# Row sums of a windowed attention: halo exponentials added on VectorE, one ones-multiplication on TensorE

### What does this kernel compute?

```python
def local_attn(x, Wqkv, Wout):          # H = 8 heads, DH = 64, W = 64
    b, n, _ = x.shape
    nw = n // W
    qkv = x @ Wqkv.T
    q, k, v = jnp.split(qkv, 3, axis=-1)
    ...
    q, k, v = map(towin, (q, k, v))
    ...
    ke, ve = (expand(k), expand(v))     # previous, own and next window
    sim = jnp.einsum('bhnid,bhnjd->bhnij', q, ke) * SCALE
    ...
    attn = jax.nn.softmax(sim, axis=-1)
    o = jnp.einsum('bhnij,bhnjd->bhnid', attn, ve)
    o = o.transpose(0, 2, 3, 1, 4).reshape(b, n, H * DH)
    return o @ Wout.T
```

### What does the change do?

VectorE adds the halo's exponentials to the tile's own, into a new tile `SUMP` of two buffers, in the step in which the exponentials are taken. For the first and the last tile, whose halo is one window, the other 64 columns are copied. TensorE multiplies `SUMP` with the ones, once for each head, where it multiplied the own part and the halo part of `PX` separately before. A new semaphore, `summed`, leads from VectorE to TensorE and to ScalarE, which must not overwrite `PX` before it was read.

```diff
@@ ScalarE, the exponentials
                             act.wait_ge(sem["pv"], after(b + off, PAIRS, r - 4))
+                            act.wait_ge(sem["summed"], after(b + off, PAIRS, r - 4))
                             act.activation(PX[:, r % 4, :, :], pB[:, :, 0:256], ACT.Exp, scale=UE[:, 0:1]).then_inc(sem["exp"], 1)
@@ VectorE, in each step
                         lows(n, b, u, p)
+                        r, off = shifted(p, LB)
+                        if held(n, off):
+                            t = r // J
+                            dve.wait_ge(sem["exp"], after(b + off, PAIRS, r))
+                            dve.wait_ge(sem["pv"], after(b + off, PAIRS, r - 2))
+                            z0, z1 = (0 if t else 64), (P if t < TT - 1 else 64)
+                            if t == 0:
+                                dve.tensor_copy(SUMP[:, r % 2, :, 0:z0], PX[:, r % 4, :, 0:z0])
+                            if t == TT - 1:
+                                dve.tensor_copy(SUMP[:, r % 2, :, z1:P], PX[:, r % 4, :, z1:P])
+                            dve.tensor_tensor(SUMP[:, r % 2, :, z0:z1], PX[:, r % 4, :, z0:z1], PX[:, r % 4, :, P + z0:P + z1], ALU.add).then_inc(sem["summed"], 1)
                         r, off = shifted(p, LP + LT)
@@ TensorE, in each step, after the products with V
-                            z0, z1 = (0 if t else 64), (P if t < TT - 1 else 64)
+                            pe.wait_ge(sem["summed"], after(b + off, PAIRS, r))
                             for v in range(2):
-                                pe.matmul(bank[DH * v:DH * v + DH, 256 + o:256 + o + P], ONES[:, :], PX[:, r % 4, v, 0:P], start=True, stop=False, skip_group_check=True)
-                            for v in range(2):
-                                last = pe.matmul(bank[DH * v:DH * v + DH, 256 + o + z0:256 + o + z1], ONES[:, :], PX[:, r % 4, v, P + z0:P + z1],
-                                                 start=False, stop=True, skip_group_check=True)
+                                last = pe.matmul(bank[DH * v:DH * v + DH, 256 + o:256 + o + P], ONES[:, :], SUMP[:, r % 2, v, :], start=True, stop=True, skip_group_check=True)
                             last.then_inc(sem["pv"], 1)
```

More of the change, by code:

```diff
@@ L434, in phase_local @@
                  "qfull", "qhigh", "qlo", "kfull", "khigh", "klo", "vfull", "vout", "mstep", "mready", "mfull", "mcopy",
-                 "sa", "max", "sb", "exp", "pv", "logs", "inverse", "outT", "othigh", "otlo", "ofull", "y", "out0", "out1", "go"]
+                 "sa", "max", "sb", "exp", "summed", "pv", "logs", "inverse", "outT", "othigh", "otlo", "ofull", "y", "out0", "out1", "go"]
         sem = open_phase(nc, used, ["b_" + n for n in names])
@@ L458, in phase_local @@
         PX, OTS, RB, ONES = sb("px", [P, 4, 2, 256]), sb("ots", [P, 2, 2, CT * P], f16), sb("rb", [P, 256]), sb("ones", [P, WIN])
+        SUMP = sb("sump", [P, 2, 2, P])
         MX, M3, MT = sb("mx", [P, 2, H]), sb("m3", [P, 2, 2, WIN], bf16), sb("mt", [P, 2, P], bf16)
```

### What did one profiled run look like?

How to read it: one execution, slowest core, us unless ns; L and a number is a source line. 1 busy time by engine, 2 the same in 40 slices (tenths; PEclk the granted TensorE clock), 3 DMA queues, 4 the chain that set the end, 5 groups by cost and what they waited for, 6 DMA issues and landing times. The chain is left out here.

```text
span 3480.4 us, 74547 instructions
## 1 busy us (share of the span) xinstructions
PE 2854.5 (82%) x28460; PEld 1558.5 (45%) x28460; DVE 1795.6 (52%) x4069; ACT 1277.1 (37%) x2906; POOL 638.2 (18%) x392
## 2 busy tenths in 40 slices
PE   4777753999999759579999994698989847999998
PEld 2443421555555424234454542355655533444443
DVE  4677657555553278243333423565656546454443
ACT  3455531333334345323333331244444423222221
POOL 4454430011010034210111103011111121001000
PEclk9899876999999979779999996799999978999999
DMA  4424221111111034312211112433334230111111
GB/s 149 110 73 121 73 41 64 44 58 51 62 39 51 29 144 146 117 37 85 68 61 56 55 61 81 131 99 88 102 87 117 63 99 25 37 49 60 36 36 37
DMA packets 123457, 255.86 MB, mean 74 GB/s; under 512 B 15328, under 2 KB 53344, under 8 KB 114096
## 3 DMA queue, kind: packets, MB, share of 16 engines
q1 hardware_dynamic: 115968, 222.10, 20.6%
q0 software_dynamic: 6016, 20.98, 2.6%
q10 hardware_dynamic: 1152, 8.39, 0.7%
HBM read 167.18 MB, written 71.40 MB: 69 GB/s over the span
## 5 line engine op out<-in xcount | busy, mean ns | idle before, releaser
L2186 DVE CUSTOM_DVE_ANT_0 c_junk<-c_pa,c_maskf 128x384 bf16<-128x384 f32 (+2 forms) x512 | 217.8, 455 | 227.8 <-PE c_pa L2286 222.3
L2032 ACT ACTIVATE c_px<-c_pb,c_ue 128x768 f32<-128x768 f32 (+2 forms) x256 | 189.7, 741 | 286.1 <-PE c_pb L2270 285.3
L2756 PE MATMUL d_ps<-d_xs,d_wfs 128*128 128x512 f16 x1024 | 247.2, 385 | 11.0 <-DVE d_bfs L2633 5.1
L2770 PE MATMUL d_ps<-d_wps,d_hs 128*128 128x512 f16 x1024 | 246.9, 381 | 2.8 <-DVE second_room L2708 1.7
L2534 ACT ACTIVATE d_hf<-d_ps,d_bfc,d_fsc 128x512 f32<-128x512 f32 x128 | 99.4, 777 | 398.9 <-PE d_ps L2757 398.9
L236 ACT ACTIVATE a_pr<-a_ps,a_nm 128x128 f32<-128x128 f32 x512 | 182.1, 373 | 166.5 <-DVE a_nm L290 144.9
L2687 DVE TENSOR_SCALAR d_hs<-d_hf,d_hsc 128x512 f16<-128x512 f32 x128 | 66.9, 523 | 290.1 <-ACT d_hf L2534 289.3
L778 DVE TENSOR_REDUCE b_mx<-b_pa 128x2 f32<-128x384 f32 x128 | 71.3, 557 | 238.7 <-PE b_pa L866 238.6
L829 PE MATMUL b_pw<-b_xs,b_ws 128*128 128x512 f16 x768 | 182.1, 389 | 10.9 <-DVE b_qs L755 7.5
L2266 PE MATMUL c_pb<-c_qs,c_ks 98*128 98x128 f16 x1152 | 132.4, 222 | 56.2 <-ACT c_px L2032 38.2
L1630 DVE TENSOR_REDUCE h_mx<-h_pa 128x2 f32<-128x1024 f32 x64 | 78.4, 1225 | 181.4 <-PE h_pa L1729 181.4
(11 more groups left out here) (483 smaller groups left out, 6637.4 us busy)
## 6 DMA issues: line engine op xcount, KB each, us to landing
room<-s_x SPq DMA_DIRECT2D x25, 1024.0 KB, 6.2
second_room<-s_x SPq DMA_DIRECT2D x16, 1024.0 KB, 5.8
c_qs<-c_qhl SPq DMA_DIRECT2D x192, 64.0 KB, 2.1
a_xc<-in_x_th SPq DMA_DIRECT2D x9, 1024.0 KB, 4.8
room<-s_xr SPq DMA_DIRECT2D x9, 1024.0 KB, 9.4
d_x<-s_x SPq DMA_DIRECT2D x9, 1024.0 KB, 5.4
a_v<-in_v_th SPq DMA_DIRECT2D x8, 1024.0 KB, 5.5
a_kh<-in_kT_th SPq DMA_DIRECT2D x32, 256.0 KB, 7.7
```

Source lines behind the costliest of these rows:

```text
L2032: act.activation(PX[:, r % 4, :, 0:w], pB[:, :, 0:w], ACT.Exp, scale=UE[:, 0:1]).then_inc(sem["exp"], 1)
L2186: dve.tensor_tensor_reduce(out=JUNK[:, (2 * p + e) % 4, 0:w].unsqueeze(1), in0=pA[e][:, 0:w].unsqueeze(1), in1=MASKF[:, 3 * P - w:].unsque ...
L2756: pe.matmul(w[:, :], WFS[:, c, P * f:P * f + P], XS[:, u, v, c, :], start=c + v == 0, stop=False)
L2770: pe.matmul(pO[t][:, :], HS[:, v, g % NH, P * t:P * t + P], WPS[:, g, :], start=g + v == 0, stop=False, skip_group_check=True)
```

### What were the times without the change?

| what | value |
|---|---|
| time, median of 3 (lowest to highest) | 3474.19 us (3472.84 to 3482.71) |
| the profiled execution: its time, its span | 3482.01 us, 3480.4 us |
| TensorE busy, share of the span | 2854.5 us, 82% |
| VectorE busy | 1795.6 us, 52% |
| ScalarE busy | 1277.1 us, 37% |
| local attention's exponentials (line 584) | 128, 688 ns each |
| multiplications with the ones there (lines 925 and 927) | 512 and 512, median 275 and 247 ns |
| mean granted TensorE clock | 0.924 of full speed |

### Did it help?

Faster: a run takes 0.64% less time than it did.

Over 18 executions of each kernel the median went from 3480.06 to 3457.23 us, a ratio of 0.9936 with a 95% interval of 0.9924 to 0.9948: about 22 us less, between 18 and 26. That the forecast time lies within 2 us of the measured one is in part luck: the kernel before came out 6 us above the median of 3 that the sum started from, and the gain about 7 us above the 15.

The account below looks back on a forecast made before the run. TensorE was taken to bound local attention, busy 542.05 of 563.10 us. Eight sequences at 1.98 us give 15.8 us, less 1 us for stray waits: 3474 - 15 = 3459 us, range 3448 to 3473.

Parts of the forecast that it names:

- the median of 3 that the sum started from: Whole kernel before the change: the starting time of the forecast sum, 3474 us.
- the 15: Local attention: the forecast total gain, 15.8 us over eight sequences with 1 us taken off, subtracted from 3474 us.
- A wide pair costs 0.22 us and a narrow one 0.11 us: TensorE in local attention: the removed multiplication pair saves 0.22 us with both neighbours, 0.11 us with one.
- Four crowded steps of sixteen return nothing: Local attention: in two wide and two narrow steps per sequence TensorE awaits VectorE's splits; an earlier end only lengthens that wait.
- VectorE's additions are free: VectorE in local attention: one more 256-element addition per step, 0.35 to 0.42 us, behind the splits, should not reach the path.
- The strongest way to the other side: Crowded steps: VectorE awaits the exponential and splits late, 0.4 us each, 13 us, giving 3487 us; slower overall given 0.07.
- 8 x 1.98 = 15.8 us: Local attention: 6 x 0.22 + 6 x 0.11 = 1.98 us saved per sequence, 15.8 us over eight.
- stray waits: Deduction from the forecast gain for stray waits: 1 us.

### Why was the prediction right about the mechanism, and short in size?

A step is one tile of 128 queries with one pair of heads, 16 to a sequence; it is wide where the tile has both neighbouring windows and narrow where it has one. Crowded are the four steps of a sequence in which TensorE waits for VectorE to split a projection's input into high and low halves. The phase is local attention from its first to its last exponential.

The main cause of the gain: TensorE, busy 542 of local attention's 563 us, does one pair of single-precision multiplications by the ones less in each of 128 steps. With that pair removed and nothing put in its place the phase took 545.65 us; with the additions as well, 545.94 us; before, 563.07 us. That is 17.1 of the 22 us measured for the kernel; about 1 us of it is an idle gap of TensorE that went along, told below.

- **A wide pair costs 0.22 us and a narrow one 0.11 us.** Right. The price was taken from the distance between starts and not from the durations of 0.28 and 0.39 us, which overlap. A wide step went from 4.46 to 4.24 us, and the six free narrow ones of a sequence fell by 0.68 us against 0.66 forecast.
- **Four crowded steps of sixteen return nothing, since TensorE waits there for VectorE's splits.** Right in six of the eight sequences. There they kept their length (5.94 and 5.94 us), the waits for the splits grew from 12.4 to 16.4 us, and with both pairs put back in these steps alone the phase took 546.11 us and the waits were again 12.4 us. In the seventh sequence TensorE does not wait for splits in these four steps; they returned 0.18 us of 0.66, the rest going to a longer wait for a copy of ScalarE (0.47 to 0.69 us) and to one for VectorE (0.26 us) that was not there before. Counting every step would have given 64 x 0.22 + 64 x 0.11 = 21.1 us. That number lies near the 22 us measured for the whole kernel, and it would still have been the wrong account of them: the steps show 17.1.
- **VectorE's additions are free, since they come behind the splits and ahead of idle time.** Right. They were put at 0.35 to 0.42 us; a wide one took a median of 0.42 us, a narrow one with its copy 0.33 us. With the additions kept and TensorE's saving taken back the phase took 563.36 us, against 563.07. The place matters, and the share of idle time does not: moved ahead of the splits, the same additions made the kernel 3497.55 us, 0.5% slower than before the change. The strongest way to the other side that the prediction named was a late start of the splits. In the changed kernel it did not come about; where the order on VectorE forced it, it cost 38.1 us in the phase.
- **The step that missed is the size of the total, 15 us.** It was the sum 8 x 1.98 = 15.8 us, less 1 us for stray waits. The phase fell by 17.1 us. Six sequences together fell by 11.75 us where 6 x 1.98 = 11.9 us were due, so stray waits took 0.1 us there. The third and the eighth are not like the others. The third went from 82.93 to 80.17 us, 2.76 us less, with 1.29 of it in two steps around a stretch in which the granted clock is 0.81 (812 to 830 us). The pair that goes away costs 0.43 us between starts there, as the first two rows below show, and idle gaps of TensorE for which the profile names no releaser shrank from 5.02 to 4.87 us. The eighth, which has no successor to project, fell by 2.62 us, 1.22 of it in one step: the third row, of the kernel before, stands behind 1.02 us of such idle time, and the changed kernel has none at this place. The kernel with the additions and all four multiplications has it too (1.30 us), the three others do not; why is open. Around it, waits for a small copy of ScalarE took some of the gain back (four of them, 2.2 us in all, 1.4 before). A sum that takes one sequence of the loop times eight leaves such sequences out.

```profile
823.72 0.64 PE L925 MATMUL b_po<-b_px,b_ones 128*64 128x128 f32 x4
824.15 0.64 PE L927 MATMUL b_po<-b_px,b_ones 128*64 128x128 f32 x4
...
1183.46 0.39 PE L921 MATMUL b_po<-b_px,second_room 128*64 128x64 f32 x5 [1.02 <-issue]
```

- **Some 5 us, 1 to 9 by the interval, lie outside local attention, and their cause is open.** Nothing in the sum stood for them. The profiles show that the other phases differ from run to run by as much: the first multiplication of window attention's scores to the last took 584.2 us before and 578.8 us after, and in the four experiments 582.2, 586.1, 582.1 and 574.9 us, in no relation to the edits. The changed kernel, the one without the additions and the one with the pairs back in the crowded steps came out 23, 24 and 26 us below the kernel before by their medians, while the phase fell by 17 us in each. So it may be more than chance. But in the profiled executions what lies outside the phase took 2917.3 us before, 2912.9 us in the changed kernel and 2911.1 us in the kernel with the additions and all four multiplications, which saves nothing in the phase and came out 2 us below the kernel before; and no run separates the one from the other.

### What carries over to other kernels?

Work taken off the engine that bounds a phase pays in the steps in which that engine does not wait, and is swallowed by the wait in the others: price it from distances between starts, step by step, and count the steps. Work moved to the other engine is free only behind what the bounding engine waits for in the same step; an engine at 60% busy loses a whole gain if the new instruction, and the wait in front of it, stand one place too early. Before multiplying one iteration's saving by the number of iterations, look at the first, the last and the slow-clock ones, and at idle gaps that belong to one iteration only.

### What did the runs show of the hardware that was not expected?

An operation of VectorE that reads two operands in SBUF can take more than twice its time beside one of GpSimd. With the additions ahead of the splits, the split (a subtraction that leaves the low half of a projection's input) took 1.52 instead of 0.69 us in 6 of the 32 times; the one shown starts at 931.33 us, 0.24 us after GpSimd's subtraction of 1.22 us. In the changed kernel the same happens to 5 of the 128 additions (over 0.8 us each), where it costs nothing. Here with GpSimd's row above it and VectorE's below:

```profile
917.43 1.16 POOL L551 TENSOR_TENSOR b_ots<-b_t,b_ots 128x512 f16<-128x512 f32 x1 [8.47 <-ACT b_ots L600]
```

```profile
917.50 1.25 DVE L793 TENSOR_TENSOR b_sump<-b_px 128x128 f32<-128x128 f32 x1
918.66 0.99 DVE L661 TENSOR_SCALAR second_room<-second_room,b_mv,b_rd 128x512 f32<-128x512 f32 x2
```

This addition of 128 elements, which takes 0.28 us elsewhere, ends at 918.75 us, 0.16 us after GpSimd's subtraction, so it stood still while that ran. The Trainium skill, SBUF — State Buffer, section "SBUF: two separate sides", says that VectorE and GpSimd share one pair of ports under an exclusive lock: an operation of VectorE with two inputs in SBUF and one of GpSimd that reads SBUF exclude each other, and the later one waits to the end of the first. By that rule, the trace agrees in both places: the addition ends 0.16 us and the split 0.54 us after GpSimd's operation. Not every row fits the order of starts: in the kernel before, a scaling of 512 elements on VectorE took 1.51 us beside GpSimd's subtraction (its median is 0.54 us), though its recorded start, 997.91 us, is 0.07 us ahead of GpSimd's.

Which instruction meets GpSimd's subtraction is settled by the order on VectorE. Behind the splits it was the addition, and TensorE did not wait for it; ahead of them it was the split, and TensorE's wait grew to 2.44 us.
